# A graph-attention and mixture-of-experts kernel on one core: edge scores regrouped by blocks of 125 sources, and token slots computed first in the routing

## What was changed

Source numbers are split by 125 instead of 128, so that `st16`, already in SBUF, serves as the table of candidates too, and `lo_tab` with its way through DRAM goes; the quotient is found by multiplying and rounding. The one-hot buffer of the destinations takes 128 partitions, of which 125 are used. The block numbers of a group's four visits lie in `blocks_i` and are loaded with one call ahead of the group's products, in place of a packed word that is shifted and masked. GpSimd makes the rows of 25 flags, and the source products wait for the pick in place of the sum. The first Gram products are put behind each of the first 18 groups. In the routing, VectorE computes the tokens before the tile numbers, ScalarE makes one of the two gate tables with 50 small operations, and the low weight parts, the second gather and the clearing of `y` move behind the barrier, the last two on GpSimd.

```diff
+        blocks_i = sbuf(ctx, "visit_blocks", [1, VISITS], I32)
...
-        dl_of = lambda t: t[0:ROWS, STAGE // 2:STAGE].bitcast(F16).rearrange("p (v n) -> p v n", n=P)
+        dl_of = lambda t: t[:, STAGE // 2:STAGE].bitcast(F16).rearrange("p (v n) -> p v n", n=P)
...
-                    for t, d, n in ((stage_lo, lo_d, P), (stage_dl, dloc_d, ROWS)):
-                        sp.dma_start(t, d[0:CHUNK, :].partition_broadcast(n)).then_inc(s_row[0], 16)
-                    st_rows = st_d.rearrange("(b r) h -> r b h", r=ROWS)
-                    for n, bs in enumerate((slice(0, LATE), slice(LATE, BLOCKS))):
-                        sp.wait_ge(s_st16, 2 * n + 2)
-                        sp.dma_start(st_rows[:, bs, :], st16[:, bs, :]).then_inc(s_stw, 16)
+                    for t, d in ((stage_lo, lo_d), (stage_dl, dloc_d)):
+                        sp.dma_start(t, d[0:CHUNK, :].partition_broadcast(P)).then_inc(s_row[0], 16)
...
+                        dve.tensor_copy(blocks_i[:, :].rearrange("a (g u) -> a u g", u=4), t_ps[0:1, :, 0:VP])
...
-                        dve.tensor_scalar(bitsVi[:, 0, :], srcVi, 7, None, ALU.arith_shift_right)
-                        link(dve.tensor_scalar(bitsVi[:, 1, :], srcVi, P - 1, None, ALU.bitwise_and))
-                        dve.tensor_copy(fV[:, 0, :], srcVi)
-                        dve.tensor_copy(fV[:, 1:3, :], bitsVi)
+                        link(dve.tensor_copy(fV[:, 0, :], srcVi))
+                        link(dve.tensor_scalar(fV[:, 1, :], fV[:, 0, :], 1.0 / ROWS, -float(ROWS // 2) / ROWS, ALU.mult, ALU.add))
+                        link(dve.tensor_scalar(fV[:, 1, :], fV[:, 1, :], WHOLE, None, ALU.add))
+                        link(dve.tensor_scalar(fV[:, 1, :], fV[:, 1, :], -WHOLE, None, ALU.add))
+                        dve.scalar_tensor_tensor(fV[:, 2, :], fV[:, 1, :], -float(ROWS), fV[:, 0, :], ALU.mult, ALU.add)
...
+                            for u in range(4):
+                                pe.transpose(t_ps[0:1, u, 0:VP], b_x[:, 3 + u:4 + u], ident[0:VP, 0:VP])
...
-            lo_tab = sbuf(c, "lo_tab", [P, HI, 4 * HEADS], F16)
...
-                        for t, d, n in ((lo_b, lo_d, P), (dl_b, dloc_d, ROWS)):
-                            sp.dma_start(t[p], d[CHUNK * i:CHUNK * (i + 1), :].partition_broadcast(n)).then_inc(s_row[p], 16)
-
-                    def tables():
-
-                        sp.wait_ge(s_stw, 32)
-                        sp.wait_ge(s_zero, 1)
-                        whole = NODES // P
-                        sp.dma_start(lo_tab[:, 0:whole, :],
-                                     st_d[0:whole * P, :].rearrange("(a p) h -> p a h", p=P)).then_inc(s_tab, 16)
-                        sp.dma_start(lo_tab[0:NODES - whole * P, whole, :], st_d[whole * P:NODES, :]).then_inc(s_tab, 16)
-                    tables()
+                        for t, d in ((lo_b, lo_d), (dl_b, dloc_d)):
+                            sp.dma_start(t[p], d[CHUNK * i:CHUNK * (i + 1), :].partition_broadcast(P)).then_inc(s_row[p], 16)
...
-                    dve.memset(lo_tab[:, :, :], 0.0).then_inc(s_zero, 1)
...
                         dve.tensor_scalar(lo_b[p], lo_b[p], iota_col[:, 0:1], None, ALU.is_equal)
-                        dve.tensor_scalar(dl_b[p], dl_b[p], iota_col[0:ROWS, 0:1], None,
+                        dve.tensor_scalar(dl_b[p], dl_b[p], iota_col[:, 0:1], None,
                                           ALU.is_equal).then_inc(s_oh, 1)
...
-                            if not (isinstance(n, int) and n == VISITS // 4 - 1):
-                                source_block(n + 1, (p + q + 1) % 2)
                             dve.wait_ge(s_sel, n + 1)
                             dve.tensor_reduce(sT[:, sl, :], pick[:, :, :, :], AX.X, ALU.add).then_inc(s_got, 1)
 
-                    def source_block(n, p):
-
-                        sl = slice(4 * n, 4 * n + 4) if isinstance(n, int) else bass.ds(4 * n, 4)
-                        if not early(n, 2):
-                            dve.wait_ge(s_sel, n - 1)
-                        dve.tensor_tensor(hi_oh[:, p, :, :], iota_row[:, 0:HI].unsqueeze(1).broadcast_to([P, 4, HI]),
-                                          hiT[:, sl].unsqueeze(2).broadcast_to([P, 4, HI]), ALU.is_equal).then_inc(s_hioh, 1)
                     dve.memset(Msim_f[:, 2 * KD * NX:], 0.0)
-                    source_block(0, 0)
                     build(0, 0, 0)
+                    for i in range(3):
+                        body(i, i // 2, i % 2)
+                    with dve.Fori(1, 3) as j:
...
                     dve.wait_ge(s_m, 1)
...
-                    body(0, 0, 0)
-                    with dve.Fori(0, 3) as j:
-                        body(2 * j + 1, j, 1)
-                        body(2 * j + 2, j + 1, 0)
                     body(7, 3, 1)
...
+                @block.gpsimd
+                def _(pool):
+                    def body(n, p):
+                        if not early(n, 2):
+                            wait_apart(pool, s_met, s_sel, n - 1)
+                        for u in range(4):
+                            v = 4 * n + u
+                            ins = pool.tensor_scalar(hi_oh[:, p, u, :], iota_row[:, 0:HI], hiT[:, v:v + 1], None, ALU.is_equal)
+                        ins.then_inc(s_hioh, 1)
+                    for n in range(VISITS // 4):
+                        body(n, n % 2)
...
                 def _(act):
-                    for n in range(FIRST):
-                        gram_high(act, n, w_ps[:, n, :])
-
                     def body(n, j, p):
                         act.wait_ge(s_grp, n + 1)
                         d = d_p[:, 4 * n:4 * n + 4, :, :] if isinstance(n, int) else d_p[:, bass.ds(4 * n, 4), :, :]
                         act.activation(d, d_ps[p][:, 0:16 * HEADS].rearrange("k (v n h) -> k v n h", v=4, n=2), ACT.Copy).then_inc(s_got_d, 1)
-                    steps(act, VISITS // 4, body)
+                    for n in range(2 * GR + 2):
+                        body(n, n // 2, n % 2)
+                    for n in range(FIRST):
+                        gram_high(act, n, w_ps[:, n, :])
+                    with act.Fori(GR + 1, VISITS // 8) as j:
+                        body(2 * j, j, 0)
+                        body(2 * j + 1, j, 1)
...
-                    for k in range(KD):
-                        ins = product(pe, m_ps[:, k, :], Wp_p[:, :, :, k * P:(k + 1) * P], simT, range(KD), KD)
-                    ins.then_inc(s_m, 1)
-                    for n in range(FIRST):
-                        gram_piece(pe, n, w_ps[:, n, :])
-                    pe.wait_ge(s_tab, 32)
+                    def gram_part(n):
+
+                        if n < KD:
+                            ins = product(pe, m_ps[:, n, :], Wp_p[:, :, :, n * P:(n + 1) * P], simT, range(KD), KD)
+                            if n == KD - 1:
+                                ins.then_inc(s_m, 1)
+                        piece, k = (n - 2) // KD, (n - 2) % KD
+                        if 0 <= piece < FIRST:
+                            i, at, parts = PIECES[piece]
+                            end = parts[-1][1]
+                            ins = product(pe, w_ps[:, piece, 0:end - at], Wp_p[:, :, :, i * P:(i + 1) * P], Wp_p[:, :, :, at:end], (k,), KD)
+                            if k == KD - 1:
+                                ins.then_inc(s_gr, 1)
 
                     def body(i, j, p):
                         pe.wait_ge(s_oh, i + 1)
                         for q in range(GR):
                             n = GR * i + q
+                            at_n = slice(4 * n, 4 * n + 4) if isinstance(n, int) else bass.ds(4 * n, 4)
+                            _, block_of = nc.values_load_multi_w_load_instructions(
+                                blocks_i[:, at_n], engines=[mybir.EngineType.PE], min_val=0, max_val=BLOCKS - 1,
+                                skip_runtime_bounds_check_because="the table counts the borders at or below a visit, of which there are BLOCKS - 1")
                             if not early(n, 2):
-                                pe.wait_ge(s_got, n - 1)
+                                pe.wait_ge(s_sel, n - 1)
                             for u in range(4):
                                 for part in range(2):
                                     h0 = 2 * HEADS * part
-                                    pe.matmul(s_ps[(p + q) % 2][:, u, :].rearrange("k (a h) -> k a h", h=HEADS), lo_b[p][:, 4 * q + u, :],
-                                              lo_tab[:, :, h0:h0 + HEADS], start=(part == 0), stop=(part == 1))
+                                    pe.matmul(s_ps[(p + q) % 2][:, u, :].rearrange("k (a h) -> k a h", h=HEADS), lo_b[p][0:ROWS, 4 * q + u, :],
+                                              st16[:, :, h0:h0 + HEADS], start=(part == 0), stop=(part == 1))
                             if not early(n, 2):
                                 pe.wait_ge(s_got_d, n - 1)
```

(56 more changed lines are left out.)

## The program it belongs to

```python
def gnn(x, src, dst, W, att_src, att_dst, bias):          # loops added to the edges
    xp = (x @ W).reshape(N, H, C)
    a_src = einsum('nhc,hc->nh', xp, att_src); a_dst = einsum('nhc,hc->nh', xp, att_dst)
    e = leaky_relu(a_src[src] + a_dst[dst], 0.2)
    alpha = softmax of e over the edges of each dst
    return relu(segment_sum(xp[src] * alpha, dst) + bias)
def ffn(x, Wp, sim, temperature, W1, b1, W2, b2):
    gate = l2norm(x @ Wp.T) @ l2norm(sim).T / temperature
    top_v, top_i = top_k(gate, 2); comb = softmax(top_v) placed at top_i
    h = gelu(x @ W1[e] + b1[e]); return sum over e of comb[e] * (h @ W2[e] + b2[e])
x = x + gnn(layernorm(x), ...)
x = x + ffn(layernorm(x), ...)
```

## Where the time went without the edit

| what | value |
|---|---|
| median of 3 executions | 2464.91 us (2464.47 to 2467.45) |
| the profiled execution, its span | 2461.99 us, 2460.2 us |
| granted TensorE clock, mean over the span | 0.901 |
| edge-score stage | 389.8 us (first product) to 619.4 us (last sum of picks) |
| granted clock at 390 to 407, 407 to 431, 431 to 600 us | 0.75, 0.61, 0.50 |
| row loads of chunks 2 to 7 issued at | 430.70, 458.81, 487.24, 514.60, 541.79, 569.00 us |
| DMA rate after the issue at 430.70, in slices of 2.4 us | 90, 336, 326, 140, 132, 140, 125, 135, 11 GB/s |
| VectorE for a group: pick, one-hot rows, sum | 574, 252, 568 ns |
| VectorE idle before a pick at 433 to 442 us | 0.30 to 0.47 us, ended by the destination products |
| weight loads of the four destination products of a group | 0.32 to 0.39 us from one to the next |
| GpSimd copy of 128x4 elements | 200 ns |
| routing and its barrier: tokens ready, last work on VectorE, first product of the experts | 1744.8, 1755.5, 1766.75 us |

### Its profile

One profiled execution on the slowest core, in us unless ns is written; L12 is line 12 of the kernel. 1 busy time (PEld: TensorE's weight loads), 2 busy tenths in 40 slices (PEclk: granted clock), 3 DMA queues, 4 the chain that ended last, 5 costly groups with the idle time before them and its releaser, 6 DMA issues. The chain is left out here.

```text
span 2460.2 us, 54240 instructions
## 1 busy us (share of the span) xinstructions
PE 2012.0 (82%) x14842; PEld 1336.7 (54%) x14843; DVE 1519.0 (62%) x4465; ACT 1119.5 (46%) x2399; POOL 719.8 (29%) x940
## 2 busy tenths in 40 slices
PE   5788896666578888888888858886499999999997
PEld 3455554444356767767666645554245454545553
DVE  6776665777766666666666669996654444434333
ACT  3333431111056666676666656663344334434332
POOL 1001000000045555555555511110233333333222
PEclk8999997555799999999999979998599999999999
DMA  6333353331058889888888867775555566565542
GB/s 244 101 110 112 113 154 91 134 128 68 1 208 298 290 296 305 287 298 298 291 289 299 290 202 216 225 219 170 221 196 204 185 237 215 176 220 169 170 155 83
DMA packets 142178, 490.03 MB, mean 199 GB/s; under 512 B 23439, under 2 KB 23647, under 8 KB 139949
## 3 DMA queue, kind: packets, MB, share of 16 engines
q0 software_dynamic: 99168, 347.42, 43.3%
q1 hardware_dynamic: 42933, 141.59, 16.2%
HBM read 418.95 MB, written 81.27 MB: 203 GB/s over the span
## 5 line engine op out<-in xcount | busy, mean ns | idle before, releaser
L1039 PE MATMUL main_ps<-rows,O 128*128 128x256 f16 x4992 | 613.8, 281 | 125.2 <-DVE acc L975 66.6
L1022 ACT ACTIVATE O<-O,pk 128x128 f16<-128x128 f16 x1664 | 503.3, 387 | 241.0 <-DVE O L992 218.0
L1039 PEld LDWEIGHTS main_ps<-rows,O 128*128 128x128 f16 x4992 | 476.6, 101 | 221.0 <-issue 78.3
L961 POOL DMA_INDIRECT rows<-projected,idx x416 | 395.4, 951 | 321.8 <-PE small_ps L1044 198.7
L1768 PE MATMUL pj_ps<-gram,xsT 128*125 128x512 f16 x1200 | 289.4, 401 | 48.2 <-ACT xsT L397 47.7
L996 DVE TENSOR_SCALAR O<-O,pk 128x128 f16<-128x128 f16 x1664 | 314.6, 271 | 14.8
L1719 PE MATMUL x_h<-w_p,gram 128*128 x1344 | 305.3, 384 | 14.2 <-ACT gram L1672 7.5
L1734 PE MATMUL x_o<-w_p,gram 128*128 x1344 | 308.0, 379 | 1.4 <-ACT gram L1688 1.4
L1768 PEld LDWEIGHTS pj_ps<-gram,xsT 128*125 128x125 f16 x1200 | 169.3, 145 | 156.4 <-ACT xsT L397 55.8
L1719 PEld LDWEIGHTS x_h<-w_p,gram 128*128 128x128 f16 x1344 | 131.4, 99 | 165.6 <-issue 24.7
L1734 PEld LDWEIGHTS x_o<-w_p,gram 128*128 128x128 f16 x1344 | 129.2, 98 | 147.1 <-issue 1.6
(11 more groups left out here) (341 smaller groups left out, 2658.9 us busy)
## 6 DMA issues: line engine op xcount, KB each, us to landing
w_f<-in_L_ffn_W_dram SPq DMA_DIRECT2D x14, 2048.0 KB
b_t<-in_L_ffn_b_dram SPq DMA_DIRECT2D x56, 512.0 KB
projected_f<-xp_f POOLq DMA_DIRECT2D x25, 500.0 KB, 3.7
projected<-xp POOLq DMA_DIRECT2D x25, 500.0 KB, 4.8
out_dram<-n_x POOLq DMA_DIRECT2D x25, 500.0 KB, 8.1
x_after_gnn_normed<-PK POOLq DMA_DIRECT2D x25, 500.0 KB, 4.3
xt<-in_x_dram SPq DMA_DIRECT2D x24, 512.0 KB, 3.4
n_own<-projected_f SPq DMA_DIRECT2D x24, 512.0 KB, 6.5
```

The source lines that it names most:

```text
L961: pool.indirect_dma_start(out=rows[:, 4 * p + k, :, :].rearrange("k n d -> k (n d)"), out_offset=None, in_=xp_d[:, :], in_offset=bass.Indi ...
L1022: ins = act.activation(O[:, k, 1 + HEADS + h, :], O[:, k, 0, :], ACT.Copy, scale=pk[:, p, k, w:w + 1])
L1039: pe.matmul(main_ps[:, h * C:(h + 1) * C], O[:, k, 1 + HEADS * a + h, :], rows[:, 4 * p + k, b, h * C:(h + 1) * C], start=first and h % 2 ...
```

## Forecast, written ahead of the run

The prediction took TensorE's queue to bound the edge-score loop. About 30 us from the edge chunks and some 3 us from routing made 33 us less, near 2432 us, range 2405 to 2475.

## On the chip

The edit saved 2.5% of the run time.

The changed kernel takes 2405.25 us (median of 8, 2401.92 to 2407.28) against 2466.82 us before (median of 8): a ratio of 0.9746, interval 0.9735 to 0.9758, or 61.6 us less. The profiled executions have spans of 2395.9 and 2460.2 us, 64.3 us apart.

| event | before, us | after, us | ahead by |
|---|---|---|---|
| VectorE's first operation of the edge scores | 389.91 | 389.60 | 0.3 |
| row load of chunk 3 issued (chunks 0 and 1 done) | 458.81 | 438.16 | 20.7 |
| sum of the destination parts (all groups done) | 619.43 | 565.24 | 54.2 |
| first copy of the routing's counts | 1720.20 | 1667.25 | 53.0 |
| tokens converted on VectorE | 1744.57 | 1688.91 | 55.7 |

What follows compares the result with a forecast made beforehand.

Steps and rivals of the forecast that it cites:

- What bounds the loop: Edge scores: TensorE's queue sets the pace before and after, a group going from 1.62 to 1.45 us.
- The term behind it: TensorE's queue: shift and mask go, 46 ns a visit; one load costs 302 ns, no longer hidden behind source products.
- The first two chunks, with the Gram products: Edge scores' start: 17 us of Gram products mostly paid again, 4 us wait for one-hots; each early chunk gains 2 us.
- The row loads: Edge-score chunks: the 3.43 us wait for the 125-partition transfer vanishes with 128 partitions.
- A later chunk of 13 groups: Edge scores: a chunk falls from 28 to about 22.5 us; six later chunks counted at 5 us each.
- The flags on GpSimd: Edge scores: VectorE gives up the 252 ns one-hot; GpSimd's four operations, 0.2 us each, run one group ahead.
- Routing: Around the barrier: tokens 2.6 us earlier, 6 us of gate products off VectorE, weights' last piece some 3 us earlier.
- The way to slower: Edge scores: four loads of 302 ns in series, group 2.35 us, chunk 33 us, kernel about 2510 us; slower 0.22.
- the two terms of the edge stage, 30 and 4: Edge scores: six later chunks at 5 us and two early ones at 2, put down as about 30 us.

## Review

### Why the prediction had the direction right and the size wrong

The main cause of the measured 61.6 us: TensorE's instruction queue, which gave the edge-score loop its pace (1.69 us a group in the median before), was relieved of the shifts and masks that unpack block numbers, and the broadcast of row numbers no longer makes the loop wait. These two parts alone, put into the kernel before, shortened the edge stage by 43.6 us and the kernel by 47 us (ratio 0.9808, interval 0.977 to 0.9847). With the packed word alone put back into the changed kernel the stage lost 30 us again; with the 125-partition broadcast alone put back, 29 us.

**What bounds the loop: right for before, wrong for after.** The forecast named TensorE's queue as the pace and kept it as the pace at 1.45 us a group. That step failed. The queue dropped out of the way and VectorE became the pace, with a group every 1.27 us where the program is unrolled and 1.39 us in the loop; TensorE waited 0.33 us for each pick. The term behind it was mis-sized: the forecast credited 46 ns a visit to shift and mask, but that is the time of an address operation that in fact stayed, and it expected the load of the four numbers to stand in the open. What went were seven shifts and masks a group. The trace gives each 36 ns, 252 ns together, but where they stood, between the destination products, they weighed more: with the packed word read at the place of the new load, so that they are what differs but for 30 ns of the load, a group took 1.68 us in the loop and in the unrolled last chunk, 0.3 and 0.4 us more than without them, and the stage was 24 us longer.

**The first two chunks, with the Gram products: the largest miss.** The 240 similarity and Gram products, 17 us ahead of the groups before, were woven into the first 18 groups. The forecast said that TensorE is the limit there, so that they are mostly paid again. That held in the first nine groups alone, where VectorE's picks waited 7.3 us for TensorE; behind them VectorE was the limit, and the products hid behind it. The first two chunks ended 20.7 us earlier, where 4 us had been put down. With the Gram products put back ahead of the groups, and nothing else, the stage was 7.9 us longer (11 us by the kernels' times); the other 13 us are the faster groups and the one row wait in that stretch.

**The row loads: right, and worth more than said.** The row numbers of the destinations were broadcast to 125 partitions before and go to 128 now. The wait for that transfer was to vanish, and it did: 12.3 us in the stage before, none after. But it would have grown: with that transfer put back the builds of the one-hot matrices waited 28.8 us, because faster groups need the rows sooner. So about half of the stage's gain would have been lost without it. The second transfer of a pair ran at some 130 GB/s to 125 partitions and at some 400 GB/s to 128, with a mean busy share of the 16 DMA engines of 0.32 and 0.99. The Trainium skill's page "DMA: Bandwidth & Descriptors" (section "Why a DMA increments its semaphore by 16 and not by 1") says that a transfer uses the largest number of engines up to 16 that divides the outermost sizes of both its sides; an estimate by that rule is 5 engines for 125 and 16 for 128. The traces agree: 5 of 16 are 0.31.

**A later chunk of 13 groups.** 22.5 us were expected; after, its row loads were issued 20.0 to 22.0 us apart, where they had been 27 to 28 us apart. The six later chunks gave 33.5 us of the 54.2, near the 30 us forecast. That nearness is luck, of two errors that cancel. The forecast took the row wait of one build, 3.43 us, for all; the six average 2.05 us. And it let the 13 groups give 2.2 us, where they gave 3.5 us. Its own terms also do not quite add: 3.43 us of waiting and 3.9 us of building are 7.3 us, not 6.6, and 28 less 22.5 is 5.5, put down as 5.

**The flags on GpSimd: harmless and of no use to the time.** The forecast took the 252 ns off VectorE as room below the pace. With the flags put back on VectorE the stage took 175.7 us against 175.6 us: they fit between a pick and its sum. GpSimd's operations took 352 ns in the median, not the 200 ns read off a copy, and still came in time.

**Routing: right in parts.** Tokens were to come 2.6 us earlier and came 2.7 us earlier; the first expert product was to come some 3 us earlier and came 7.7 us earlier. VectorE's last operation before the barrier came 6 us earlier, the barrier followed it by 0.3 us instead of 4.2 us, and the weights' split behind the barrier gave 2.3 us back. The barrier is what the forecast left out: before, GpSimd's queue drained until 1759.5 us, 3.5 us after it had issued the second gather, while VectorE and TensorE were done; the change moves that gather behind the barrier, and after it GpSimd's drain ended 1.3 us ahead of VectorE's work. This is read from the traces and was not tried by itself.

**The way to slower did not happen.** It was that the four block numbers would be four loads of 302 ns in series; the trace has one load of 332 ns for the four.

The forecast of 33 us is thus short by 28.6 us: 16.7 us in the first two chunks, 3.5 us in the later ones, 4 us because the two terms of the edge stage, 30 and 4, were written as about 30, and some 5 us in the routing, less about 1 us given back between the two.

### What to carry to other kernels

When a queue of short instructions sets a loop's pace, count its register operations and see which can go; reading the packed word earlier saved 6 us of stage, not unpacking it 24 us more. Then ask which engine comes next: once it is another one, work of the relieved engine costs less (of some 13 us of Gram products 8 us were hidden), while a transfer that was only just late becomes the limit. An operation that fills the gap between two dependent ones, as the flags did, is not worth moving.

### What the hardware showed that was not expected

- One register load of four numbers took 332 ns, of one number 302 ns.
- Seven queue operations recorded at 36 ns, 252 ns together, lengthened a group of the unrolled last chunk by at least 0.4 us (1.68 us with them, 1.27 us without, where VectorE is the limit): as they stood here, between products, they cost the queue more than their recorded length.
- In the loop, where the sum's destination and the count that it waits for are computed, it started 0.15 us after its pick's end; in the unrolled groups it followed at once. That is 0.12 us a group, 1.39 against 1.27 us. Which of the two makes the gap was not tried.
- The granted clock of TensorE rose to its upper level (1.0, 2.4 GHz) at about 403.5 us, among the woven products, and was back at its lower level (0.50, 1.2 GHz) by 431 us, after the last of them had ended at 425.3 us; before, it had been 0.61 in the mean from 407 to 431 us. In the first nine groups, where TensorE was the limit, the rise showed: three Gram products took 1.44 us before it and 0.81 us behind it, a group 2.69 and 1.71 us. Where VectorE was the limit it did not: 1.27 us a group at either level. By stretch, after (the columns are busy us of PE, PEld, DVE, ACT and POOL, then clock, DMA share and GB/s):

```profile
407.00:431.00 24.00, 18.62 (x258) 12.80 (x255) 21.16 (x33) 3.59 (x16) 22.04 (x60) 0.91 0.38 144
431.00:459.00 28.00, 15.51 (x198) 14.06 (x199) 26.15 (x38) 4.64 (x19) 27.89 (x67) 0.50 0.32 123
```
